# An attention and FFN layer: TensorE's side work placed by ScalarE's time, and rotation products of 1024 columns

### What is the reference?

```python
# x: (4, 8192, 1024); 16 heads of 64; HIDDEN 3072
xn = layernorm(x)
q, k, v = split(xn @ w_qkv)                    # each (4, 8192, 16, 64)
q, k = rmsnorm(q) * q_scale, rmsnorm(k) * k_scale
q, k = rope(q), rope(k)                        # x * cos + rot(x) * sin, halves of 32
attn = softmax((q / 8) @ k.T)                  # over 8192 keys
s = (attn @ v) @ w_proj + b_proj
h = silu(xn @ (w_gate / 127).T) * (xn @ (w_up / 127).T)
g = silu(h @ (w_down / 127).T)
return x + s * g
```

### Which lines change?

The plan walks the intervals one by one and keeps a budget in microseconds: the time of two exponentials, plus what other ScalarE work falls into this interval, less the scores. Steps are taken while the budget lasts; "pv" and "z" come first, then projections, then FFN, then outputs. The order of the projection groups is changed so that tiles with a query job and tiles without one alternate. On VectorE, each half of a head is multiplied by cosine and sine in one instruction of 1024 columns, and both halves are scaled by one instruction. Weight loads and some waits follow the new order.

```diff
+STEP, SWITCH, SCORES, EXPS = 0.2155, 0.1, 0.64, 1.995
...
     def fill(self):
+        order = [x for k in range(1, NTO) for x in ((0, k), (1, NTO - 1 + k))]
+        order += [(1, NT - 1)] + [(1, t) for t in range(NTO)]
+        order += [(pg, t) for pg in (2, 3) for k in range(NTO) for t in (NTO + k, k)]
...
-        for v in range(-1, NB):
-            mine = []
-            while prep and len(mine) < 4 and sum(x[0] == "h" for x in mine + prep[:1]) < 4:
-                mine.append(prep.pop(0))
...
-            self.part(v, mine, due)
+        for i in range(NL):
+            room = min(room, 0.5) + EXPS + extra[i] - SCORES if i < NI else 1000.0
+            while room > 0.5 * STEP:
+                if group is None:
+                    if v < NB and i >= 8 * v + LAG:
+                        group, of = ("z" if z else "pv", v), 8 if z else 16
+                        v, z = (v + 1, False) if z else (v, True)
+                    elif prep and i >= 2:
+                        group, of = prep.pop(0), 8
+                        ready = i + 10
+                    elif not prep and ffn and not due and (i >= ready or len(ffn) < NFG):
+                        group, of = ffn.pop(0), 8
+                    elif not ffn and outs and i >= max(ready, outs[0][0]):
+                        group, of = outs.pop(0)[1], 8
+                    else:
+                        break
+                    k = 0
+                    now = group[0] if group[0] in ("pv", "z") else "f"
+                    room -= SWITCH if now != kind else 0.0
+                    kind = now
+                self.pe[i].append((group, k))
+                room -= STEP
+                k += 1
+                if k == of:
+                    self.at[group] = i
+                    s, group = group, None
                     if s[0] == "h" and s[2]:
                         due.append((i + 3, ("b", s[1])))
+                    elif s[0] == "g" and s[1] % 2:
+                        extra[i + 2] += 0.95
+                    elif s[0] == "d" and s[2] == 2:
+                        extra[i + 2] += 0.52
+                        ready = i + 10
+            if due and due[0][0] <= i:
                 s = due.pop(0)[1]
                 self.pe[i] += [(s, 0), (s, 1)]
+                room -= 2 * STEP
+                extra[i + 3] += 0.52
+                extra[i + 4] += 0.52
...
-        cost = {"nz": 0.85, "na": 0.7, "zr": 0.85, "no": 0.7, "ra": 1.35, "rb": 0.7, "rc": 1.35,
-                "rd": 0.7, "re": 0.7, "ww": 1.25, "gy": 0.7, "ox": 0.7}
+        cost = {"nz": 0.85, "na": 0.7, "zr": 0.85, "no": 0.7, "ra": 1.25, "rb": 1.25, "rc": 0.7,
+                "rd": 0.7, "re": 1.25, "ww": 1.25, "gy": 0.7, "ox": 0.7}
...
+                if step < 2:
+                    r = raw[j % 2][step]
+                    read[step] = tick.up(ve.scalar_tensor_tensor(
+                        out=mm[step][:, :, :], in0=r.unsqueeze(1).to_broadcast([128, 2, TT]),
+                        scalar=scl[:, 2 * kind + step:2 * kind + step + 1], in1=both[:, :, :],
+                        op0=ALU.mult, op1=ALU.mult))
                 elif step == 2:
+                    ve.wait_ge(v_c, read[1])
+                    tick.up(ve.tensor_tensor(out=oo_[j % 3][:, 0, :], in0=mm[0][:, 0, :],
+                                             in1=mm[1][:, 1, :], op=ALU.subtract))
                 else:
+                    ve.tensor_tensor(out=oo_[j % 3][:, 1, :], in0=mm[1][:, 0, :], in1=mm[0][:, 1, :],
                                      op=ALU.add).then_inc(v_ro, 1)
...
+                ve.tensor_tensor(out=kst[:, :, :], in0=oo_[j % 3][:, :, :],
+                                 in1=rstdk[j % 2].unsqueeze(1).to_broadcast([128, 2, TT]),
+                                 op=ALU.mult).then_inc(v_ks, 1)
```

More of the change, by code:

```diff
@@ L84, in fill @@
     def fill(self):
+        order = [x for k in range(1, NTO) for x in ((0, k), (1, NTO - 1 + k))]
+        order += [(1, NT - 1)] + [(1, t) for t in range(NTO)]
+        order += [(pg, t) for pg in (2, 3) for k in range(NTO) for t in (NTO + k, k)]
         prep = []
[L87 to L99, removed]
+        vn = NT
+        for pg, t in order:
+            s = self.add_load(pg, t)
+            if pg:
+                j = self.add_job(pg, t, 0, s)
+                prep += [("h", j, 0), ("h", j, 1), ("v", vn, 0, s)]
+            if t < NTO:
+                j = self.add_job(pg, t, 1, s)
+                prep += [("h", j, 0), ("h", j, 1)]
+            if pg:
                 prep.append(("v", vn, 1, s))
+                vn += 1
         ffn = []
@@ L110, in fill @@
                 ffn += [("d", m, 0), ("d", m, 1), ("d", m, 2)]
-        outs = {}
+        outs = []
         for qt in range(NQT - 1):
[L113 to L117, removed]
+            first = 8 * (4 * (NQT * (NPAIR - 1) + qt) + 5) + LAG
+            outs += [(first, ("o", qt, oo)) for oo in range(NC)]
@@ L118, in fill @@
         self.at = {}
+        extra = [0.0] * (NL + 8)
         due = []
-        start = None
-        for v in range(-1, NB):
-            mine = []
-            while prep and len(mine) < 4 and sum(x[0] == "h" for x in mine + prep[:1]) < 4:
-                mine.append(prep.pop(0))
[L125 to L130, removed]
-            self.part(v, mine, due)
@@ L133, in part @@
[L133 to L155, removed]
+        group, k, of = None, 0, 0
@@ new lines, in fill @@
+        v, z = 0, False
+        kind, room, ready = None, 0.0, 0
+        for i in range(NL):
[24 more added lines that the diff above has]
+                    s, group = group, None
@@ L156, in part @@
                     if s[0] == "h" and s[2]:
                         due.append((i + 3, ("b", s[1])))
-                k += 1
-            if v >= 0 and due and due[0][0] <= i:
+                    elif s[0] == "g" and s[1] % 2:
[4 more added lines that the diff above has]
+            if due and due[0][0] <= i:
                 s = due.pop(0)[1]
@@ L162, in part @@
                 self.at[s] = i
+                room -= 2 * STEP
+                extra[i + 3] += 0.52
+                extra[i + 4] += 0.52
+                ready = i + 14
+        assert not prep and not ffn and not outs and not due and v == NB and group is None
     def number(self):
@@ L186, in number @@
         self.left = last
-        self.last_of_load = {}
+        self.last_of_load, self.last_of_pg, self.v_of = {}, {}, {}
         for s in self.event:
[L189 to L192, removed]
+            if s[0] in ("h", "v"):
+                n = self.jobs[s[1]][3] if s[0] == "h" else s[3]
+                self.last_of_load[n] = s
+                self.last_of_pg[self.loads[n][0]] = s
+                if s[0] == "v":
+                    self.v_of[s[1]] = n
         self.last_job_of_load, self.job_no = {}, {}
@@ L218, in place @@
                 self.act[i + 4].append(("rk", s[1]))
-                post(i + 6, ("re", s[1], 0), ("re", s[1], 1))
+                post(i + 6, ("re", s[1]))
             elif s[0] == "v" and s[2]:
@@ L248, in place @@
                 self.done[s] = i
-                if s[0] == "re" and s[2]:
+                if s[0] == "re":
                     self.pool[i + 1].append(("ks", s[1]))
@@ L271, in place @@
                 if s[1] >= NT + 4:
-                    assert seen[("re", s[1] - 3, 1)] < seen[("ra", s[1])]
-                assert seen[("rd", s[1])] < seen[("re", s[1], 0)]
+                    assert seen[("re", s[1] - 3)] < seen[("ra", s[1])]
+                assert seen[("rd", s[1])] < seen[("re", s[1])]
             elif s[0] == "g" and s[1] >= 6:
@@ L292, in loads_on_sync @@
                     if qt:
-                        j = NT + 1 + qt - 1
-                        sy[self.done[("re", j, 1)] + 2].append(("qb", 0, qt))
+                        j = self.job_no[(0, qt, 1)]
+                        sy[self.done[("re", j)] + 2].append(("qb", 0, qt))
                 else:
@@ L326, in loads_on_sync @@
             self.pool[8 * (4 + k)].append(("cv", k))
-        self.pool[8].append(("wq", 1))
-        self.pool[self.at[self.last_of_load[NT + NTO - 2]] + 1].append(("wq", 2))
-        self.pool[self.at[self.last_of_load[NT + NTO - 2 + NT]] + 1].append(("wq", 3))
+        self.pool[0].insert(0, ("wq", 1))
+        self.pool[self.at[self.last_of_pg[0]] + 1].append(("wq", 2))
+        self.pool[self.at[self.last_of_pg[1]] + 1].append(("wq", 3))
         self.pool[8 * 80].append(("wpc",))
@@ L406, in build_program @@
         cs = [at(40960 + 4096 * k, 1024, F32) for k in range(3)]
-        mm = [at(53248 + 2048 * k, TT, F32) for k in range(4)]
-        oo_ = [[at((61440, 65536, 96256)[k] + 2048 * f, TT, F32) for f in range(2)]
-               for k in range(3)]
+        mm = [three(at(53248 + 4096 * k, 2 * TT, F32), TT) for k in range(2)]
+        oo_ = [three(at(o, 2 * TT, F32), TT) for o in (61440, 65536, 96256)]
         raw = [[at(69632 + 4096 * k + 2048 * f, TT, F32) for f in range(2)] for k in range(2)]
```

(34 more changed lines are left out.)

### What does the profiler show before the change?

One profiled execution on the slowest core, in us unless ns is written; L12 is line 12 of the kernel. 1 busy time (PEld: TensorE's weight loads), 2 busy tenths in 40 slices (PEclk: granted clock), 3 DMA queues, 4 the chain that ended last, 5 costly groups with the idle time before them and its releaser, 6 DMA issues.

```text
span 4849.5 us, 101667 instructions; the slowest of 8 cores (4832.0 to 4849.5 us)
## 1 busy us (share of the span) xinstructions
PE 4597.5 (95%) x33728; PEld 1715.9 (35%) x33728; DVE 2338.2 (48%) x3198; ACT 4605.0 (95%) x4649; POOL 402.7 (8%) x533
## 2 busy tenths in 40 slices
PE   5769999999999999999999999999999999998998
PEld 2423344344343333333333333333333333332333
DVE  6967776767765333433333333333333333333334
ACT  6869999999999999999999999999999999999997
POOL 0002222222221000000000000000000000000000
PEclk8989999999999999999999999999999999999999
DMA  7764344443454232222223122232123212133222
GB/s 215 268 197 141 99 128 134 138 121 116 118 139 128 80 82 73 77 81 71 59 66 105 59 67 68 72 91 67 59 70 101 60 61 66 49 99 121 107 103 96
DMA packets 149842, 491.36 MB, mean 101 GB/s; under 512 B 23824, under 2 KB 40592, under 8 KB 132656
## 3 DMA queue, kind: packets, MB, share of 16 engines
q1 hardware_dynamic: 126048, 392.96, 25.9%
q0 software_dynamic: 23312, 91.91, 6.9%
HBM read 419.90 MB, written 113.12 MB: 110 GB/s over the span
## 4 chain that ended last, share of the span: by engine, by line
PE 77%; issue 7%; ACT 7%; DVE 7%; DMA 2%; DVEq 0%; SPq 0%; ACTq 0%; POOLq 0%
PE psc L844 20%; PE pf L862 15%; PE pf L906 14%; PE pf L878 9%; PE pf L914 7%; ACT ring L1061 6%; PE pf L768 6%; PE pf L785 3%; DVE ph L1209 1%; DVE ring L1200 1%; DMA v_scr<-ph 1%; ACT ph L1085 1%; PE pf L778 1%; DVE ph L1158 0%; DVE ph L1174 0%
## 5 line engine op out<-in xcount | busy, mean ns | idle before, releaser
L1061 ACT ACTIVATE ring<-psc,cbias 128x1024 bf16<-128x1024 f32 x4096 | 4217.6, 1198 | 116.2 <-PE psc L847 94.0
L844 PE MATMUL psc<-qb,kb 64*128 64x512 bf16 x4096 | 1296.3, 383 | 101.2 <-ACT ring L1061 98.2
L847 PE MATMUL psc<-qb,kb 64*128 64x512 bf16 x4096 | 1305.9, 385 | 0.0
L862 PE MATMUL pf<-ring,vb 128*64 128x512 bf16 x4096 | 1037.6, 386 | 9.3 <-DVE ph L1248 9.2
L864 PE MATMUL pf<-ring,vb 128*64 128x512 bf16 x4096 | 1038.9, 387 | 0.0
L906 PE MATMUL pf<-ph 128*128 128x512 bf16 x3072 | 749.0, 381 | 0.2
L844 PEld LDWEIGHTS psc<-qb,kb 64*128 64x128 bf16 x4096 | 288.8, 93 | 1070.9 <-issue 1041.5
L862 PEld LDWEIGHTS pf<-ring,vb 128*64 128x64 bf16 x4096 | 394.2, 110 | 531.4 <-issue 283.7
L878 PE MATMUL pf<-ring,onesz 128*32 128x512 bf16 x8192 | 537.5, 383 | 6.9 <-DVE ph L1257 6.5
L1312 DVE TENSOR_TENSOR pvs<-pf,pvs 128x512 f32<-128x512 f32 x192 | 132.6, 691 | 713.5 <-PE pf L864 713.5
L906 PEld LDWEIGHTS pf<-ph 128*128 128x128 bf16 x3072 | 260.3, 98 | 421.9 <-issue 175.4
(11 more groups left out here) (97 smaller groups left out, 3388.9 us busy)
## 6 DMA issues: line engine op xcount, KB each, us to landing
ph<-xn_scr SPq DMA_DIRECT2D x63, 1024.0 KB, 5.8
ph<-wg_bf SPq DMA_DIRECT2D x192, 256.0 KB, 2.6
ph<-wu_bf SPq DMA_DIRECT2D x192, 256.0 KB, 2.6
ph<-wd_bf SPq DMA_DIRECT2D x64, 768.0 KB, 4.2
ph<-cs_t SPq DMA_DIRECT2D x71, 512.0 KB, 7.7
ring<-x_t SPq DMA_DIRECT2D x15, 2048.0 KB, 12.3
xn_scr<-ph SPq DMA_DIRECT2D x16, 1024.0 KB, 4.9
kb<-kt_scr SPq DMA_DIRECT2D x128, 128.0 KB, 3.5
```

Of the source, the lines that this page charges most:

```text
L844: te.matmul(sbank(b), kb[0:64, c * 128:(c + 1) * 128], qb[0:64, qt * TT:(qt + 1) * TT], start=True, stop=True, tile_position=(0, 0))
L847: te.matmul(sbank(b + 1), kb[64:128, c * 128:(c + 1) * 128], qb[64:128, qt * TT:(qt + 1) * TT], start=True, stop=True, tile_position=(64, ...
L862: te.matmul(out[0:64, :], vb[:, c * 128:c * 128 + 64], pr[:, 0:512], start=first, stop=last, tile_position=(0, 0))
L1061: sc.activation(out=slot(g), in_=psc[:, 512 * b:512 * b + 1024], func=AF.Exp, bias=cbias[:, 0:1], scale=1.0).then_inc(a_exp, 1)
```

### What were the times without the change?

| | |
|---|---|
| span of the profiled execution (slowest core) | 4849.5 us; its own time 4851.21 us |
| PE, ACT, DVE, POOL busy | 4597.5 (95%), 4605.0 (95%), 2338.2 (48%), 402.7 us (8%) |
| exponentials, L1061, first and last start | 308.2 and 4814.0 us |
| 200 to 300 us | DVE busy 94.44 us, PE 75.33, clock 0.88 |
| 300 to 400 us | clock 0.87 |
| 1400 to 1600 us and 4200 to 4400 us | clock 0.96 |
| ACT idle before L1061, waiting for scores | 94.0 us in 160 waits |
| PE idle before L844, waiting for exponentials | 98.2 us in 212 waits |
| DVE 128x1024 product with scalar, L1356 | mean 1219 ns |
| ACT L1068 and L1073, two for each of 79 jobs | mean 629 and 643 ns |
| ACT L1092 (tanh, 512 columns) x64 | mean 685 ns |
| PE L785 (values, 256 columns) x1536 | mean 273 ns |

### Faster or slower?

Faster: a run takes 0.7% less time than it did.

The kernel with the change takes 0.993 of the time before (95% interval 0.9906 to 0.9954): about 4818.5 us against 4851, 33 us less. The forecast was 4705 us, 146 less.

The account below looks back on a forecast made before the run. ScalarE (4290 us) and TensorE (4210 us plus some 75 of switching) were taken to bound the loop nearly equally. Of 217 us above 4290, about 140 back, with some 10 before the loop, gave 4705 us, range 4650 to 4790.

Parts of the forecast that it names:

- ScalarE's floor: Exponential loop: 2048 intervals of 1.99 us plus wide tanh, narrow steps and pairs, the least time for ScalarE, 4290 us.
- TensorE's total and the moved work: Loop: scores and 13390 steps take TensorE 4210 us; work moves from the over-full projection stretch towards the end.
- 75 of switching: Loop: some 75 us of switching on TensorE, besides its 4210 us for scores and steps.
- The gain where ScalarE's work is uneven: Loop: evenly counted steps make the engines wait in turn; putting steps where ScalarE is long helps return about 140 us.
- Jitter takes 30: Loop: jitter keeps 30 us of the 217 us above 4290 us from being won back.
- the low clock of the early stretch: Early stretch: a clock of 0.87 keeps some 15 us from being won back.
- 30 us for the projection of values: Projection of values: 256 columns an instruction cost more than a step, some 30 us not won back.
- The slack at the end: End of the loop: TensorE has slack there, towards which work from the over-full projection stretch can move; no separate size.
- Ten us ahead of the loop: Before 308 us: VectorE sets the pace, so 17 jobs at about 0.8 us give some 10 us more.
- The rival that wide vector instructions hold up a bank's release (4890 us): Loop: bank releases behind 1.2 us vector instructions stall TensorE, ScalarE runs dry, clock falls, 4890 us; chance of slower 0.05.

### Why the forecast had the side right and the size wrong

The change made the kernel 33 us faster (4818.5 against 4851 us, ratio 0.993), where 146 us had been forecast, 4705 us with a range from 4650 to 4790. The main cause of the outcome: the plan by ScalarE's time removed 101 us of short gaps in the exponentials, which was its purpose, and its denser order of TensorE's groups opened 68 us of long ones (40 gaps of 1 us or more with 112.7 us, against 18 with 45.0). Worked out from the trace of the slowest core, which has 41 long gaps: 16 of them, 42 us, come just behind a wait of TensorE ahead of a sum step of the key and query norms, in 11 of them for VectorE's eviction of a PSUM bank (before: 2 gaps, 2.7 us); 3, 29 us, behind a wait for a load (before: 1, 18 us); 7, 20 us, are tanh steps that wait for VectorE (before: 5, 9 us); the other 15, 27 us, are mixed. Repairs gave back what can be shown of it: a second buffer for the tile that VectorE scales and a store takes away, 26 us; the sum steps placed at least one interval after the last user of their bank, 34 us; both, 60 us (4758.15 us, measured once), with which 1 long gap of 1.3 us behind a sum step's wait is left; a third buffer for output tiles besides, to 4749 to 4756 us.

Point by point:

- **ScalarE's floor: right.** ScalarE's work in the loop was put at 4290 us. By the distances measured between its steps (0.997 us for an exponential, 0.946 more for each of 96 wide tanh, 0.52 for each of 222 narrow steps) it is 4289 us, and these distances are the same in both kernels.
- **TensorE's total and the moved work: right.** It was put at 4210 us and 75 of switching. Both plans hold 13390 steps, a load of 4273 us by the new plan's own prices, near ScalarE's, and steps went from the crowded projections (intervals 128 to 511, 7.3 an interval to 6.8) to the last 256 intervals (5.1 to 6.0). The distance between scores was taken as 2.15 us where the rows have 2.16; that is under 10 us on TensorE's total.
- **The gain where ScalarE's work is uneven: right in kind.** Over 1152 FFN intervals (640 to 1791) the shortfall halved, 81.7 to 40.9 us.
- **"Jitter takes 30": the step that failed.** Of the 217 us over ScalarE's floor the forecast left 75: 30 for jitter, 30 for the projection of values, 15 for the low clock of the early stretch. With no reserve left on TensorE, it let only small irregularities remain and had no term for banks, loads and stores that come late. What remains is 173 us of shortfall, 113 of it in gaps of 1 us or more. That is 98 us more than the allowances and most of the 113 us by which the time was missed. The first 128 intervals alone have 55 us, where 39 stood before; what the low clock takes of it was not measured apart.
- **30 us for the projection of values: wrong.** No working stands with it; the row at hand was a mean duration of 273 ns for 256 columns, and a duration is not the distance to the next instruction. Six of these in a row took 0.83 us (1156.68 us of the trace after); less the last one's 0.273, five distances of 0.111 us are left, so two of them cost 0.22 us, a step like any other.

```profile
1156.68 0.83 PE L793 MATMUL pf<-ph 128*128 128x256 bf16 x6
```

- The Trainium skill, page "TensorE: Matmul & The Clock Gate", section "Back-to-back issue gap", gives 262 cycles for 256 columns at full clock, which is 0.109 us by an estimate at 2.4 GHz; the trace agrees with 0.111 us. The same section's 131 ns for sustained 512 columns is not what this kernel shows: its steps stand 0.216 us apart.
- **The slack at the end: it was spent, not only used.** The forecast counted on moving work there and on nothing being lost by it. Before, the last 256 intervals ran 8 us over ScalarE's floor. With the output groups packed closer they ran 18 over, and VectorE waited 23.6 us for stores of output tiles, 1.1 before. A third output buffer, added to the two other repairs, took 8 us of it back (19.6 to 11.8).
- **Ten us ahead of the loop: turned over.** Ten us were forecast from VectorE's wider instructions in the prologue. In the old plan they brought the first exponential 7 us forward (305.8 to 298.7); a product took 1.38 us, not the 1.22 that was taken over from another instruction. The new plan with the old narrow instructions put it 8 us back (313.7), and together it came at 308.4. In the change a load of projection weights is issued during the prologue, and stores wait longer there (ScalarE waited 28.7 us for the store of values, 7.1 before). But in the old plan with the wide instructions that wait also rose, to 22.9 us, and the weight load's place was not tried by itself, so its part stays open. The single tile under the scaling was at least as dear: with a second tile the first exponential came at 300.9.
- **The rival that wide vector instructions hold up a bank's release (4890 us): fallen as a cause of loss.** The waits it named exist, but with the old narrow instructions in the new plan the kernel took 4831.8 to 4834.8 us, 13 to 16 more than with the wide ones, and had more long gaps (49 against 40). The wide ones are less work in all: 2 x 1.38 against four of about 0.8 us, and one scaling of 1.23 for two of 0.74. So the test speaks of width and work together: a harm of the width that is smaller than what the saved work brings is not excluded. The mean clock, which the rival had falling, was 0.980 on the slowest core after and 0.983 before.
- The Trainium skill, page "Perfetto Trace Analysis", section "Optimizing Scalar/DVE Operations", says that breaking up instructions may let work finish sooner when an unsaturated VectorE or ScalarE causes bubbles elsewhere. VectorE was 47% busy and did cause them, and here the measurement decides the other way: the narrow instructions, which are also more work, made the kernel 13 to 16 us slower.
- The Trainium skill, page "Perfetto Trace Analysis", section "Optimization Strategy", says that a gap which repeats for a stretch on the engine that should be saturated can mean too few SBUF or PSUM buffers. The second buffer bore this out with 26 us.

What stays open: of the 117 us of shortfall with all three repairs, some 16 us are one wait for the first load of normalised input, in the kernel before as well (18 us); about 40 are in the FFN, half of it the tanh steps that wait for VectorE, one at each tile's start (17.6 us of such waits after the change, 8.6 before). Repairs of these were not tried, and neither was a plan that keeps a small reserve on TensorE in every interval, so it is open how much of the loss such a reserve would have hidden.

### What carries over to other kernels?

When two engines are scheduled to equal load, a wait that was hidden by one engine's slack becomes time. Before pricing such a plan, list what each group waits for beyond its own engine: the eviction of its bank, and on the evicting engine every instruction in order ahead of that, with any store it waits for; a tile that is computed and stored once per group needs a second buffer once groups come closer than its store takes. Sum the gaps of the bottleneck engine by length: many short ones are a matter of pacing, a few long ones of buffers and placement.

### What did the runs show of the hardware?

- An instruction's duration on TensorE is not its price: 512 columns last 0.38 us and start 0.216 us apart, 256 columns last 0.273 and start 0.11 apart.
- A product of 1024 columns with a repeated operand and two fp32 inputs took 1.38 us on VectorE, where the one of 1024 columns in the FFN took 1.22; some of the four narrow ones it replaces had also taken longer (0.77 to 0.82) than the 0.69 us of other instructions of that size.
- After the stall at 370 us, in which TensorE did nothing from 371 to 377.6 us, the scores at 378.18 us took 0.60 us each instead of 0.39. The granted clock was 1.00 (2.4 GHz) until 374 us, 0.50 (1.2 GHz) from 376 to 380, and 1.00 again from 382 on. So long gaps on TensorE go with a second cost: the stretch from 320 to 600 us had a mean clock of 0.93 after the change, 0.97 before, and 0.99 with both repairs. How much time that cost by itself was not measured.
